# Two edits to the second pass of a binary residual block on 8 cores: column sums to TensorE, one upper half in four to GpSimd

## The chip, the cores and the metric

The kernel runs on the 8 cores of one Trainium2 chip. Each core works out 32 of the 256 output channels, for all 32 images; no core waits for another. The metric is the device time in microseconds (us) of the slowest core. Engines are named as in the profile: PE is TensorE (matmuls), PEld its weight loads, DVE is VectorE, ACT is ScalarE, POOL is GpSimd, SP is SyncE, from which the DMAs of this part are issued.

## The reference

Two binary convolutions with batch norm, a residual and a two-sided ReLU each:

```
a1  = sign(x)                              # alpha*(sign((x-beta)/alpha)+beta)
out = batchnorm(conv3x3(a1, sign_weights(w1)), g1, b1) + x
x1  = maxout(out) = pos1*relu(out) - neg1*relu(-out)
a2  = sign(x1)
out = batchnorm(conv3x3(a2, sign_weights(w2)), g2, b2) + x1
y   = maxout(out) with pos2, neg2
```

Here x is 32 x 256 x 28 x 28. A binarized weight is sign(w - mean) times a scale plus the mean, with one mean and one scale per output channel. So a convolution is the product of signs, plus the mean times a sum that all output channels share: for each output position the sum of the signs over all 256 input channels and the 3x3 box around it. Below it is called the box sum; with it go terms for the border, kept as "masks".

## The kernel before, in words

Channels are split in two halves of 128 (o = 0 lower, o = 1 upper); a plane of 784 positions is worked on as two tiles of 14 rows (r = 0, 1; 392 positions each). The first pass ends near 262 us in the profile; it leaves the first convolution of all 32 images in `conv` and is not touched by the change, but for `box_sums`, which serves both passes.

The second pass goes over the images m = 0 to 31 once, and each engine has its own program of one step per image, in an order written out by hand; semaphores tie the programs together. For one image:

- PE, `finish_spread` (L576): puts the border and box term of the first convolution into the PSUM bank `prod[:, o]` (L510). For o = 1 it first puts the upper half of x there, as a product with a float32 unit matrix (`finish_input`, L564, matmuls at L573). That saves another engine the addition of x.
- DVE, `normalize` (L1061): conv * scale + PSUM, into `late` (float32, four slots), once for each half (L1068).
- POOL, `add_input` (L1362): adds the lower half of x to `late`, in place (L1366).
- ACT, `signs2` (L765): takes sign(x1) by two activations on each half (L780, L782), upper half first.
- DVE, `larger_sign` (L1079, L1081) three images later: the larger of the two is the sign that goes on, into the padded planes `q`.
- SP: loads each half of x of image m + 3 as soon as the half of image m is used up (the third slot of `xs`), then moves the core's own 32 channels of x1 out of `late` by a DMA. SP waits in order, so a wait for one half holds back everything behind it.

Every fourth image, (m - START) % QUAD == 3 with START = 6 and QUAD = 4 (m = 1, 5, ..., 29), PE leaves the upper half out and DVE adds it into PSUM instead (`add_upper`, L1076). The remainder (m - START) % 4 is called the step below: steps 0 to 3.

The second convolution runs beside this, on groups (g) of four images, six or more images late. Per group: PE sums the signs over channels and over three rows (`channel_sums`, L496); DVE copies this 14 x 30 band from PSUM to the tile `vert` at step 1 (`copy_channel_sums2`, L1102); POOL adds three columns of it in two instructions, `hor` at step 2 (L1288) and `box` at step 3 (L1291); a step later PE puts masks and box into the group's result (`spread2`, L609, with L616 and L618). PE's products of the second convolution itself (`products2`, L602) are dealt out between these. DVE copies the group's result out of PSUM (L1096) and takes its statistics (L1119). For the last group DVE makes the two column additions itself (`last_box_sums`, L1108 and L1109). At step 0 DVE also works on the core's own x1 (`own_branch` L1087, `own_maxout` L1091).

After the last image PE finishes the products of groups 6 and 7, DVE takes the last statistics, and normalization and output of all groups follow.

Of the kernel before, what the change touches and what calls it, by code (L numbers as in the profile page):

```python
# [20 lines left out]
TAPS, KERNEL = 9, 3  # L21
# [60 lines left out]
def binary_resnet_block(nc, x, w1, w2, params, ident16, rows16, const32, out):  # L82
# [5 lines left out]
    with ctx:  # L88
# [118 lines left out]
        def band(flat, start):  # L207

            return flat[:, start:start + BAND].rearrange("p (r c) -> p r c", c=PAD_COLS)[:, :, 0:SIDE]

        def window(n, h, tap, r):
            return band(q[:, n % Q_SLOTS, :], h * PLANE + (ROWS * r + tap // KERNEL) * PAD_COLS + COL0 - 1 + tap % KERNEL)

# [42 lines left out]
        def upper_by_vector(m):  # L256

            return (m - START) % QUAD == QUAD - 1

        def chan_quad(n):  # L260

# [48 lines left out]
        fin_used = sem("fin_used")  # L310
        x_added = sem("x_added")
        upper_added = sem("upper_added")
        own_moved = [sem(f"own_moved{j}") for j in range(QUAD)]
        signs_done = sem("signs_done")
        q2_ready = sem("q2_ready")
# [41 lines left out]
        @block.sync  # L357
        def _(sp):
            part = FAN // W1_PARTS

            def load_x(n):
                sp.dma_start(xs[:, n % X_SLOTS, :, :].rearrange("p o f -> p (o f)"), x[n]).then_inc(
                    x_loaded[n % X_SLOTS], 16)

            def load_half(m, o):

                sp.dma_start(xs[:, m % X_SLOTS, o, :], x[m, :, o * PIX:(o + 1) * PIX]).then_inc(
                    half_loaded[o][m % X_SLOTS], 16)

            for o in range(HALVES):  # L370
                for c in range(W1_PARTS):
                    sp.dma_start(wraw[:, o, c * part:(c + 1) * part],
                                 w1[o * 128:(o + 1) * 128, c * part:(c + 1) * part]).then_inc(w1_loaded[o][c], 16)
            for k in range(X_SLOTS):
                load_x(k)
            sp.dma_start(w2raw, w2).then_inc(w2_loaded, 16)
            sp.dma_start(masks[:, :, :].rearrange("p a b -> p (a b)"), rows16[:, 128:128 + TILE].bitcast(fp16)).then_inc(masks_loaded, 16)
            sp.dma_start(place[:, :, 0, :], rows16[:, 128 + TILE:].bitcast(bf16).rearrange(
                "p (j m) -> p j m", j=QUAD)).then_inc(ones_loaded, 16)
            for k in range(X_SLOTS, IMAGES):  # L380

                sp.wait_ge(q_ready, k - X_SLOTS + 1)
                load_x(k)
            sp.wait_ge(q_ready, IMAGES)
            for m in range(X_SLOTS):
                for o in (1, 0):
                    load_half(m, o)

            sp.wait_ge(stat_term, IMAGES)
            sp.wait_ge(box_edged, QUADS)  # L390
            for at, lo, hi in mask_rows:
                end = at + hi - lo
                one = rows16[at:end, 128:128 + TILE].bitcast(fp16).rearrange("p (g f) -> p g f", g=1)
                sp.dma_start(box[at:end, :, :], one.to_broadcast([hi - lo, QUADS, TILE])).then_inc(mask_rows_loaded, 16)
            for m in range(IMAGES):
                g, j = m // QUAD, m % QUAD

                for o in (1, 0):
                    if o == 0:
                        sp.wait_ge(x_added, m + 1)  # L400
                    elif upper_by_vector(m):
                        sp.wait_ge(upper_added, m // QUAD + 1)
                    else:
                        sp.wait_ge(fin_term, 2 * m + 2)
                    if m + X_SLOTS < IMAGES:
                        load_half(m + X_SLOTS, o)


                sp.wait_ge(fin_used, 2 * (QUAD * g + 1) + 2)
                sp.dma_start(x1(g)[OWN * j:OWN * j + OWN, :], late[0:OWN, m % V_SLOTS, 0, :]).then_inc(own_moved[j], 16)  # L410
            for g in range(QUADS):
                sp.wait_ge(out_ready, g + 1)
                sp.dma_start(out[g], x1(g)).then_inc(out_stored, 16)
            sp.wait_ge(out_stored, 16 * QUADS)

        @block.tensor
        def _(pe):
# [158 lines left out]
            def finish_spread(m, o):  # L576
                if m == 0 and o == 0:
                    pe.wait_ge(place_ready, 2)
                    pe.wait_ge(mask_rows_loaded, 16 * len(mask_rows))
                if m == 1 and o == 0:  # L580
                    pe.wait_ge(place_ready, 3)
                if m:

                    pe.wait_ge(fin_used, 2 * m + o - 1)
                add = o == 1 and not upper_by_vector(m)
                if add and m:
                    finish_input(m)
                spread(prod[:, o, :, :], m, o, start=not add).then_inc(fin_term, 1)
# [20 lines left out]
            def spread2(g, halves=(0, 1)):  # L609
                if g == 0:  # L610
                    pe.wait_ge(masks_loaded, 16)
                pe.wait_ge(box_ready, QUADS + g + 1)
                for r in halves:
                    part = slice(64 * r, 64 * r + 64)
                    flat = masks[part, :, :].rearrange("p r c -> p (r c)")
                    nc.tensor.matmul(z2_bank(g, r)[:, 0:TILE], place2[part, :], flat, start=False, stop=False,  # L616
                                     skip_group_check=True)
                    last = nc.tensor.matmul(z2_bank(g, r)[:, 0:TILE], place2[part, :], box[part, g, :], start=False,  # L618
                                            stop=True, skip_group_check=True)
                last.then_inc(z2_done if 1 in halves else first_done, 1)  # L620

            pe.wait_ge(c16_loaded, 16)
# [70 lines left out]
        def _(act):  # L693
# [71 lines left out]
            def signs2(m):  # L765
# [6 lines left out]
                    act.wait_ge(q2_used, (m - Q_SLOTS) // QUAD + 1)  # L772
                if m >= 2:
                    act.wait_ge(q2_ready, m - 1)
                for o in (1, 0):
                    if o == 0:
                        act.wait_ge(x_added, m + 1)
                    else:
                        act.wait_ge(fin_used, 2 * m + 2)
                    nc.scalar.activation(inner(m)[:, o, :, :], late[:, slot, o, :].rearrange(rc, c=SIDE), ACT.Sign,  # L780
# [92 lines left out]
        def _(dve):  # L873
# [224 lines left out]

            def copy_channel_sums2(g):
                dve.wait_ge(chan_done, QUADS + g + 1)  # L1100
                dve.wait_ge(box_ready, QUADS + g)
                copy(vert[:, 0:BAND], term[:, 0, 0:BAND]).then_inc(chan_copied, 1)  # L1102

            def last_box_sums():

                left = COL0 - 1
                dve.wait_ge(chan_copied, 2 * QUADS)
                link(tt(hor[:, :, :], band(vert, left), band(vert, left + 1), ALU.add))  # L1108
                tt(box[:, QUADS - 1, :].rearrange(rc, c=SIDE), hor[:, :, :], band(vert, left + 2),  # L1109
                   ALU.add).then_inc(box_ready, 1)  # L1110

            def statistics2(g):
                if g < QUADS - 1:
# [91 lines left out]
            for m in range(IMAGES + 3 * QUAD):  # L1205
# [6 lines left out]
                    own_branch(g)  # L1212
                if step == 1 and 0 <= g < QUADS:
                    copy_channel_sums2(g)
                    if g == QUADS - 1:
                        last_box_sums()
                if step == 2 and 0 <= g - 1 < QUADS - 1:
                    copy_z2(g - 1)
                if m < IMAGES and upper_by_vector(m):
# [27 lines left out]
        def _(pool):  # L1247
# [21 lines left out]
                    last = copy(D2[:, at:at + hi - lo], tappart[:, 0, :, :].rearrange("p a t -> p (a t)")[:, lo:hi])  # L1269
                last.then_inc(rows_ready, 1)  # L1270

            def box_sums(k, part=None):

                g, step, left = k % QUADS, 3 * k if k < QUADS else 2 * QUADS + k - 2, COL0 - 1
                if part in (None, 0):
                    pool.wait_ge(chan_copied, k + 1)
                if k >= QUADS and part == 0:

                    pool.wait_ge(fin_term, 2 * QUAD * (k - QUADS + 1))
                if k < QUADS:  # L1280
                    tt(vert[:, 0:BAND], sums[:, 0:BAND], sums[:, PAD_COLS:PAD_COLS + BAND], ALU.add).then_inc(pool_step, 1)  # L1281
                    pool.wait_ge(pool_step, step + 1)
                    tt(vert[:, 0:BAND], vert[:, 0:BAND], sums[:, 2 * PAD_COLS:2 * PAD_COLS + BAND],
                       ALU.add).then_inc(pool_step, 1)
                    pool.wait_ge(pool_step, step + 2)
                if part in (None, 1):

                    tt(hor[:, :, :], band(vert, left), band(vert, left + 1), ALU.add).then_inc(pool_step, 1)  # L1288
                    pool.wait_ge(pool_step, step + 3)
                if part in (None, 2):  # L1290
                    tt(box[:, g, :].rearrange(rc, c=SIDE), hor[:, :, :], band(vert, left + 2),  # L1291
                       ALU.add).then_inc(box_ready, 1)

                    pool.wait_ge(box_ready, k + 1)

            def edge_values():

# [64 lines left out]
            def add_input(m):  # L1362
                slot = m % V_SLOTS
                pool.wait_ge(half_loaded[0][m % X_SLOTS], 16 * (m // X_SLOTS + 1))
                pool.wait_ge(fin_used, 2 * m + 1)
                tt(late[:, slot, 0, :], late[:, slot, 0, :], xs[:, m % X_SLOTS, 0, :], ALU.add).then_inc(x_added, 1)  # L1366

            for s in range(Q_SLOTS):
                nc.gpsimd.memset(q[:, s, :].bitcast(fp32), 0.0).then_inc(zeroed, 1)
# [14 lines left out]
            tt(edge_strip, edge_all[:, 0:2], edge_all[:, 2:4], ALU.add).then_inc(strips_ready, 1)  # L1384
            pool.wait_ge(group_done, GROUPS * IMAGES)
            nc.gpsimd.memset(D_flat, 0.0).then_inc(cleared, 1)
            for m in range(IMAGES + 3 * QUAD):
                g, step = (m - START) // QUAD, (m - START) % QUAD
                if m < IMAGES:
                    add_input(m)  # L1390
                if step and 0 <= g < QUADS - 1:
                    box_sums(QUADS + g, step - 1)
            pool.wait_ge(final_ready, 1)
            for g in LINE_BY_POOL:
                pool.wait_ge(normal_ready, ON_VECTOR.index(g) + 1)
# [81 lines left out]
```

## Time and profile before

| what | value |
|---|---|
| median of 3 runs | 438.72 us (438.64 to 438.87) |
| the profiled execution | 438.6 us |
| its span, slowest core (core 3) | 436.8 us |
| spans of all cores | 433.6 to 436.8 us |
| PE busy | 366.1 us, 84% of the span |
| DVE busy | 394.5 us, 90% |
| ACT busy | 349.4 us, 80% |
| POOL busy | 157.9 us, 36% |

The span runs from the first to the last instruction of a core; 1.8 us of the execution lie around it. A time in a row is counted from the start of the core's span. In a timeline row the first number is the start, the second the duration; "x2" is two instructions merged; a bracket at the end gives the idle time ahead of it and what ended that. An engine's next instruction can start some 0.08 us before the recorded end of the one ahead of it.

### The profile page before, as it was taken

The numbers are of one execution on the slowest core, as the hardware profiler recorded it, in microseconds if no ns is written. First come the engines' busy times: TensorE is split into PE (matmuls) and PEld (weight loads), VectorE is DVE, ScalarE is ACT, GpSimd is POOL, SyncE is SP. The second block draws the span as 40 slices with busy tenths as digits, with TensorE's granted clock in tenths as the row PEclk, the third lists the DMA queues.
The fourth block names the chain that finished last, engine by engine and source line by source line (L and its number), as shares of the span: only waits on it lengthen the run. The fifth ranks groups of instructions, "written<-read, shape, count | busy, mean of one in ns | idle before, by whom it ended". The sixth has DMA issues, their size and how long they took to land. (4 is left out here: it accounts for less than half of the span.)

```text
span 436.8 us, 8402 instructions; the slowest of 8 cores (433.6 to 436.8 us)
## 1 busy us (share of the span) xinstructions
PE 366.1 (84%) x3233; PEld 188.2 (43%) x3233; DVE 394.5 (90%) x620; ACT 349.4 (80%) x463; POOL 157.9 (36%) x184
## 2 busy tenths in 40 slices
PE   0189899899999999999999624879989989898963
PEld 0045445455555554545545312234444444444431
DVE  4579989999999999999999987599999999999686
ACT  1898988789899998989977435889889899899055
POOL 7005730440400304006052404437566475565022
PEclk9999989999999999999999965589999999999968
DMA  7978232424334233232070023767867768650006
GB/s 207 341 199 289 83 140 75 147 75 148 94 129 149 95 127 136 91 144 75 2 221 2 1 31 83 248 186 223 251 186 231 216 173 257 210 164 21 2 37 257
DMA packets 19293, 62.75 MB, mean 144 GB/s; under 512 B 3206, under 2 KB 4022, under 8 KB 19126
## 3 DMA queue, kind: packets, MB, share of 16 engines
q1 hardware_dynamic: 18678, 61.92, 44.6%
q8 instruction: 25, 0.41, 0.4%
q10 hardware_dynamic: 576, 0.30, 0.3%
q14 instruction: 14, 0.11, 0.1%
HBM read 55.79 MB, written 3.21 MB: 135 GB/s over the span
## 5 line engine op out<-in xcount | busy, mean ns | idle before, releaser
L558 PE MATMUL prod<-q,w1t 128*128 128x392 f16 (+3 forms) x1152 | 199.2, 330 | 0.7 <-ACT w1t L802 0.7
L558 PEld LDWEIGHTS prod<-q,w1t 128*128 128x128 f16 x1152 | 109.7, 98 | 83.5 <-issue 12.4
L1366 POOL TENSOR_TENSOR late<-late,xs 128x784 f32<-128x784 f32 x32 | 61.3, 1914 | 72.7 <-DVE late L1068 72.7
L780 ACT ACTIVATE q<-late,small 128x784 f16<-128x784 f32 x64 | 66.4, 1037 | 15.5 <-DVE q L1081 7.2
L1068 DVE SCALAR_TENSOR_TENSOR late<-conv,small,prod 128x784 f32<-128x784 int16 x64 | 64.9, 1020 | 8.2 <-PE prod L510 8.1
L743 ACT ACTIVATE late<-late 128x784 f32<-128x784 f32 x64 | 54.7, 855 | 18.2 <-DVE late L987 17.6
L987 DVE SCALAR_TENSOR_TENSOR late<-term,small,conv 128x784 f32<-128x784 f32 x60 | 61.7, 1028 | 6.4 <-PE term L510 6.4
L782 ACT ACTIVATE w1t<-late,small 128x784 f16<-128x784 f32 x64 | 65.9, 1029 | 0.0
L980 DVE TENSOR_TENSOR conv<-conv,late 128x1568 int16<-128x1568 int16 x64 | 65.0, 1015 | 0.1
L972 DVE SCALAR_TENSOR_TENSOR late<-late,prod 128x784 int16<-128x784 int16 x64 | 61.7, 964 | 2.9 <-ACT late L738 2.7
L738 ACT ACTIVATE late<-prod 128x784 int16<-128x784 f32 x64 | 52.5, 820 | 10.8 <-PE prod L558 10.6
L1281 POOL TENSOR_TENSOR vert<-sums 128x420 f16<-128x420 f16 x8 | 7.2, 906 | 144.4 <-ACT sums L762 144.4
L702 ACT ACTIVATE q<-xs,small 128x1568 f16<-128x1568 f32 x32 | 54.0, 1689 | 0.0
L573 PE MATMUL prod<-xs,c 128*128 128x392 f32 x96 | 44.2, 589 | 9.7 <-DVE late L1068 9.0
L602 PE MATMUL prod<-q,w2t 128*32 128x378 f16 (+3 forms) x792 | 37.7, 327 | 1.5 <-DVE conv L1096 1.5
L1081 DVE TENSOR_TENSOR q<-q,w1t 128x1568 f16<-128x1568 f16 x32 | 37.0, 1155 | 0.5 <-ACT w1t L782 0.5
L972 DVE SCALAR_TENSOR_TENSOR conv<-conv,prod 128x784 int16<-128x784 int16 x32 | 30.9, 966 | 0.3 <-ACT conv L738 0.3
L738 ACT ACTIVATE conv<-prod 128x784 int16<-128x784 f32 x32 | 26.1, 815 | 5.8 <-PE prod L558 5.3
L573 PEld LDWEIGHTS prod<-xs,c 128*128 128x128 f32 x96 | 18.7, 217 | 27.5 <-DVE late L1068 16.6
L510 PE MATMUL prod<-box,place 64*128 64x392 f16 x132 | 23.7, 369 | 7.8 <-DVE late L1068 4.0
L602 PEld LDWEIGHTS prod<-q,w2t 128*32 128x32 f16 x792 | 19.1, 96 | 14.7 <-issue 3.3
L510 PEld LDWEIGHTS prod<-box,place 64*128 64x128 bf16 x132 | 6.1, 95 | 35.4 <-issue 19.4
(222 smaller groups left out, 384.0 us busy)
## 6 DMA issues: line engine op xcount, KB each, us to landing
xs<-x SPq DMA_DIRECT2D x32, 784.0 KB, 4.4
xs<-x SPq DMA_DIRECT2D x64, 392.0 KB, 4.8
conv<-late SPq DMA_DIRECT2D x32, 98.0 KB, 4.3
out<-conv SPq DMA_DIRECT2D x8, 392.0 KB, 2.8
conv<-w SPq DMA_DIRECT2D x6, 384.0 KB, 9.0
conv<-w SPq DMA_DIRECT2D x1, 1152.0 KB, 18.6
c<-const ACTq DMA_DIRECT2D x1, 192.0 KB, 10.9
box<-rows SPq DMA_DIRECT2D x2, 85.8 KB
```

The source lines that it names most:

```text
L558: last = nc.tensor.matmul(prod[:, i, r, 0:TILE].rearrange(rc, c=SIDE)[:, part[0], part[1]], w1c[:, GROUP_CHUNKS * i + c, :], window(n, h, ...
L573: nc.tensor.matmul(prod[:, 1, r, 0:TILE], ident32, xs[:, m % X_SLOTS, 1, TILE * r:TILE * r + TILE], start=True, stop=False)
L602: last = nc.tensor.matmul(z2_bank(g, r)[OWN * j:OWN * j + OWN, 0:TILE].rearrange(rc, c=SIDE)[:, part[0], part[1]], w2t[:, h, tap, :], wind ...
L738: nc.scalar.activation(to.rearrange("p (r c) -> p r c", r=2), prod[:, i, :, 0:TILE], ACT.Copy, scale=1.0 / PACK).then_inc(upper_ready, 1)
L743: nc.scalar.activation(z[:, o, :], z[:, o, :], ACT.Square, accum_out=zsq[:, o, n:n + 1]).then_inc(squared, 1)
L780: nc.scalar.activation(inner(m)[:, o, :, :], late[:, slot, o, :].rearrange(rc, c=SIDE), ACT.Sign, bias=bias_sign[:, o:o + 1], scale=scale_ ...
L782: last = nc.scalar.activation(other_sign[:, m % 2, o * PIX:(o + 1) * PIX], late[:, slot, o, :], ACT.Sign, bias=bias_sign[:, o:o + 1], scal ...
L972: stt(to.rearrange("p (r c) -> p r c", r=2), up.rearrange("p (r c) -> p r c", r=2), -PACK, prod[:, i, :, 0:TILE], ALU.mult, ALU.add).then_ ...
L980: tt(whole, whole, hl[:, n % 2, i - 1, :, :].rearrange("p o f -> p (o f)"), ALU.add).then_inc(ready, 1)
L987: stt(z[:, o, :].rearrange("p (r c) -> p r c", r=2), stat_bank(n)[:, :, 0:TILE], boxval[:, o:o + 1], conv[:, n, o, :].rearrange("p (r c) - ...
L1068: stt(late[:, slot, o, :].rearrange("p (r c) -> p r c", r=2), conv[:, m, o, :].rearrange("p (r c) -> p r c", r=2), scale[:, o:o + 1], prod ...
L1366: tt(late[:, slot, 0, :], late[:, slot, 0, :], xs[:, m % X_SLOTS, 0, :], ALU.add).then_inc(x_added, 1)
```

## The change

Two edits in the second pass.

1. Column sums. POOL's two additions per group and DVE's two for the last group go. PE multiplies the band of row sums three times, shifted by one column each time, where it multiplied the finished box once: three matmuls for one, in each of the two tiles. As the band is now read by PE, it has two buffers, `vert` and `sums` in turn; DVE's copy into one waits for PE's use of the band two groups earlier in place of POOL's box.
2. Upper halves. For images of step 1 (m = 3, 7, ..., 31) PE leaves out the float32 products of x. POOL adds the upper half to `late` as well, behind the lower half of the same image. For these images ACT and SP take the lower half first and then wait for POOL's second addition (`upper_summed`).

```diff
+        def row_sums(g):
+            return sums if g % 2 else vert
+        def upper_by_pool(m):
+            return (m - START) % QUAD == 1
 # SP
-                for o in (1, 0):
+                for o in (0, 1) if upper_by_pool(m) else (1, 0):
                     if o == 0:
                         sp.wait_ge(x_added, m + 1)
                     elif upper_by_vector(m):
                         sp.wait_ge(upper_added, m // QUAD + 1)
+                    elif upper_by_pool(m):
+                        sp.wait_ge(upper_summed, m // QUAD + 1)
 # PE
-                add = o == 1 and not upper_by_vector(m)
+                add = o == 1 and not upper_by_vector(m) and not upper_by_pool(m)
...
-                pe.wait_ge(box_ready, QUADS + g + 1)
+                pe.wait_ge(chan_copied, QUADS + g + 1)
+                rows3 = row_sums(g)
                 for r in halves:
...
-                    last = nc.tensor.matmul(z2_bank(g, r)[:, 0:TILE], place2[part, :], box[part, g, :], start=False,
-                                            stop=True, skip_group_check=True)
+                    for right in range(KERNEL):
+                        last = nc.tensor.matmul(z2_bank(g, r)[:, 0:TILE].rearrange(rc, c=SIDE), place2[part, :],
+                                                band(rows3[part, :], COL0 - 1 + right), start=False,
+                                                stop=right == KERNEL - 1, skip_group_check=True)
 # ACT
-                for o in (1, 0):
+                for o in (0, 1) if upper_by_pool(m) else (1, 0):
                     if o == 0:
                         act.wait_ge(x_added, m + 1)
+                    elif upper_by_pool(m):
+                        act.wait_ge(upper_summed, m // QUAD + 1)
 # DVE
             def copy_channel_sums2(g):
                 dve.wait_ge(chan_done, QUADS + g + 1)
-                dve.wait_ge(box_ready, QUADS + g)
-                copy(vert[:, 0:BAND], term[:, 0, 0:BAND]).then_inc(chan_copied, 1)
-            def last_box_sums():
...
+                if g < 2:
+                    dve.wait_ge(box_ready, QUADS)
+                else:
+                    dve.wait_ge(z2_done, g - 1)
+                copy(row_sums(g)[:, 0:BAND], term[:, 0, 0:BAND]).then_inc(chan_copied, 1)
 # POOL, in add_input(m), behind the lower half
+                if upper_by_pool(m):
+                    pool.wait_ge(half_loaded[1][m % X_SLOTS], 16 * (m // X_SLOTS + 1))
+                    pool.wait_ge(fin_used, 2 * m + 2)
+                    tt(late[:, slot, 1, :], late[:, slot, 1, :], xs[:, m % X_SLOTS, 1, :],
+                       ALU.add).then_inc(upper_summed, 1)
...
-            for m in range(IMAGES + 3 * QUAD):
-                g, step = (m - START) // QUAD, (m - START) % QUAD
-                if m < IMAGES:
-                    add_input(m)
-                if step and 0 <= g < QUADS - 1:
-                    box_sums(QUADS + g, step - 1)
+            for m in range(IMAGES):
+                add_input(m)
```

## Rows read from the trace of the kernel before

**Rows 1.** Spans and mean granted TensorE clock of two cores.

```profile
core 3: 436.8 us, clock 0.946
core 7: 436.2 us, clock 0.955
```

**Rows 2.** Busy time by stretch, core 3: PE, PEld, DVE, ACT, POOL, clock, DMA.

```profile
300.00:400.00 100.00, 93.48 (x1344) 43.83 (x1342) 99.97 (x115) 89.59 (x95) 60.87 (x37) 1.00 0.66 196
```

**Rows 3.** DVE timeline of core 3, images 19 to 21 of the second pass.

```profile
344.17 0.97 DVE L1081 TENSOR_TENSOR q<-q,w1t 128x1568 f16<-128x1568 f16 x1
...
346.00 0.58 DVE L1102 CAST vert<-term 128x420 f16<-128x420 f32 x1
...
347.44 1.48 DVE L1081 TENSOR_TENSOR q<-q,w1t 128x1568 f16<-128x1568 f16 x1
348.84 1.02 DVE L1068 SCALAR_TENSOR_TENSOR late<-conv,small,prod 128x784 f32<-128x784 int16 x1
...
351.67 1.08 DVE L1081 TENSOR_TENSOR q<-q,w1t 128x1568 f16<-128x1568 f16 x1
352.67 1.02 DVE L1068 SCALAR_TENSOR_TENSOR late<-conv,small,prod 128x784 f32<-128x784 int16 x1
...
356.37 1.00 DVE L1081 TENSOR_TENSOR q<-q,w1t 128x1568 f16<-128x1568 f16 x1
```

**Rows 4.** POOL timeline of the same stretch.

```profile
346.22 1.86 POOL L1366 TENSOR_TENSOR late<-late,xs 128x784 f32<-128x784 f32 x1 [2.81 <-DVE late L1068]
350.03 1.89 POOL L1366 TENSOR_TENSOR late<-late,xs 128x784 f32<-128x784 f32 x1 [1.95 <-DVE late L1068]
351.88 1.57 POOL L1288 TENSOR_TENSOR hor<-vert 128x392 f16<-128x392 f16 x1
...
355.67 0.87 POOL L1291 TENSOR_TENSOR box<-hor,vert 128x392 f16<-128x392 f16 x1
```

**Rows 5.** ACT timeline of the same stretch: the signs of image 19 begin.

```profile
349.00 1.04 ACT L780 ACTIVATE q<-late,small 128x784 f16<-128x784 f32 x1
```

**Rows 6.** The loads of halves of x (L367) from 265 to 400 us.

```profile
DMA to landing us min/median/max: 3.2/4.6/7.0
```

**Rows 7.** DVE timeline of core 3, images 3 to 6.

```profile
276.42 1.02 DVE L1068 SCALAR_TENSOR_TENSOR late<-conv,small,prod 128x784 f32<-128x784 int16 x1
279.15 1.03 DVE L1068 SCALAR_TENSOR_TENSOR late<-conv,small,prod 128x784 f32<-128x784 int16 x1 [1.71 <-PE prod L510]
...
283.72 1.03 DVE L1068 SCALAR_TENSOR_TENSOR late<-conv,small,prod 128x784 f32<-128x784 int16 x1 [1.71 <-PE prod L510]
...
285.55 1.02 DVE L1068 SCALAR_TENSOR_TENSOR late<-conv,small,prod 128x784 f32<-128x784 int16 x1
...
291.62 1.03 DVE L1068 SCALAR_TENSOR_TENSOR late<-conv,small,prod 128x784 f32<-128x784 int16 x1 [0.73 <-PE prod L510]
```

**Rows 8.** PE and POOL timelines of core 3, images 3 and 4.

```profile
280.28 2.95 PE L573 MATMUL prod<-xs,c 128*128 128x392 f32 x4 [0.85 <-DVE late L1068]
...
277.59 1.84 POOL L1366 TENSOR_TENSOR late<-late,xs 128x784 f32<-128x784 f32 x1 [3.60 <-DVE late L1068]
```

**Rows 9.** DVE timeline of core 7, images 5 and 6.

```profile
283.95 1.02 DVE L1068 SCALAR_TENSOR_TENSOR late<-conv,small,prod 128x784 f32<-128x784 int16 x1
...
291.15 1.03 DVE L1068 SCALAR_TENSOR_TENSOR late<-conv,small,prod 128x784 f32<-128x784 int16 x1 [1.87 <-PE prod L510]
```

**Rows 10.** Busy time by stretch, core 7, columns as in Rows 2.

```profile
286.00:290.00 4.00, 4.00 (x25) 1.66 (x16) 3.29 (x4) 4.00 (x6) 2.07 (x2) 0.50 0.35 76
```

**Rows 11.** The chain that ended last, core 3: start, duration, what.

```profile
401.42 3.12 PE prod L602 x67
...
406.95 0.17 PE prod L618 x2
...
413.90 0.18 PE prod L618
```

**Rows 12.** The page's group of the float32 products of x, all 24 images.

```profile
L573 PE MATMUL prod<-xs,c 128*128 128x392 f32 x96 | 44.2, 589 | 9.7 <-DVE late L1068 9.0
```

More of the change, by code:

```diff
@@ L312, in binary_resnet_block @@
         upper_added = sem("upper_added")
+        upper_summed = sem("upper_summed")
         own_moved = [sem(f"own_moved{j}") for j in range(QUAD)]
@@ L1100, in copy_channel_sums2 @@
                 dve.wait_ge(chan_done, QUADS + g + 1)
-                dve.wait_ge(box_ready, QUADS + g)
-                copy(vert[:, 0:BAND], term[:, 0, 0:BAND]).then_inc(chan_copied, 1)
-            def last_box_sums():
[L1106 to L1110, printed above, removed]
+                if g < 2:
[3 more added lines that the diff above has]
+                copy(row_sums(g)[:, 0:BAND], term[:, 0, 0:BAND]).then_inc(chan_copied, 1)
             def statistics2(g):
@@ L1214, in _ @@
                     copy_channel_sums2(g)
-                    if g == QUADS - 1:
-                        last_box_sums()
                 if step == 2 and 0 <= g - 1 < QUADS - 1:
@@ L1270, in rows2, with box_sums @@
                 last.then_inc(rows_ready, 1)
[L1272 to L1294, printed above, removed]
+            def box_sums(g):
+                left = COL0 - 1
+                pool.wait_ge(chan_copied, g + 1)
+                tt(vert[:, 0:BAND], sums[:, 0:BAND], sums[:, PAD_COLS:PAD_COLS + BAND], ALU.add).then_inc(pool_step, 1)
+                pool.wait_ge(pool_step, 3 * g + 1)
+                tt(vert[:, 0:BAND], vert[:, 0:BAND], sums[:, 2 * PAD_COLS:2 * PAD_COLS + BAND],
+                   ALU.add).then_inc(pool_step, 1)
+                pool.wait_ge(pool_step, 3 * g + 2)
+                tt(hor[:, :, :], band(vert, left), band(vert, left + 1), ALU.add).then_inc(pool_step, 1)
+                pool.wait_ge(pool_step, 3 * g + 3)
+                tt(box[:, g, :].rearrange(rc, c=SIDE), hor[:, :, :], band(vert, left + 2), ALU.add).then_inc(box_ready, 1)
+                pool.wait_ge(box_ready, g + 1)
             def edge_values():
```

## The prediction

> **What bounds the kernel now.** I read the spans first, then busy time by stretch, then the timelines of the engines that share data, and the chain last. Core 3 is the slowest, 436.8 us, with core 7 at 436.2 [rows 1]; the execution took 438.6, so 1.8 lie around the span, and the median of the runs shown, 438.72, is 0.1 above it. All sums below start from 438.6. In the second pass from 300 to 400 us DVE is busy 99.97 of 100 us, PE 93.5, ACT 89.6, POOL 60.9, at full clock (1.00) [rows 2]. So DVE sets the pace, and the reader is to see in its timeline that no row there carries a bracket with idle time [rows 3]. Time taken from PE or POOL in this stretch gives nothing by itself; time added to DVE counts in full.
>
> Ahead of it, up to 291.62, DVE does wait for PE: 1.71, 1.71 and 0.73 us on core 3 [rows 7]. Behind it, from 401.42 to 414.08, the chain lies on PE alone [rows 11].
>
> **What the rows say of DVE and POOL together.** `larger_sign` (L1081) takes 0.97 us when POOL is idle, but 1.48 and 1.08 beside POOL's add [rows 3]. The add of image 19 ends at 346.22 + 1.86 = 348.08 and L1081 at 347.44 + 1.48 = 348.92, that is 0.84 later; the add of image 20 ends at 351.92 and L1081 at 352.75, 0.83 later [rows 3, 4]. L1081 makes hardly any progress until POOL is done. It holds the other way too: `hor`, dispatched at 351.88, ends at 353.45, 0.70 behind the end of L1081, and lasts 1.57 where its sister `box` needs 0.87 [rows 4]. So the two exclude each other, and in this place the DVE instruction, which had waited longer, went ahead of POOL's next one. `normalize` (L1068), with one input from PSUM, keeps its 1.02 beside the add at 350.03 [rows 3, 4].
>
> The Trainium skill has this in "SBUF — State Buffer", section "Who interferes with whom": a VectorE instruction with two SBUF inputs and a GpSimd instruction that reads SBUF lock each other out, and the one issued later waits for the whole of the other. By proportional sharing instead of a lock, the add moved here would cost DVE half as much or so; the trace agrees with the lock (0.84 and 0.83 behind the end).
>
> **Edit 2 in the steady stretch.** Take image 19. Its lower add still ends at 348.08, L1081 of image 17 still at 348.92. The new upper add is dispatched just behind the first, as `hor` was at 351.88, and so waits for L1081: it needs 1.86 less what passes before it touches data, 0.17 (0.87 - 0.70 of the two sisters), so 1.69, and ends at 350.6. The lower add of image 20, which began at 350.03, now begins there and ends near 352.45 instead of 351.92. L1081 of image 18, dispatched at 351.67, then ends at 352.45 + 0.83 = 353.3 instead of 352.75: DVE loses 0.53. The next L1081 (356.37) lasts 1.00, 0.03 over the free 0.97, for the end of `box` at 356.54; with `box` gone that returns. Net 0.5 us per group on the engine that sets the pace. It holds for images 7, 11, ..., 27: six groups, 3.0 us. Behind image 31 no lower add follows that could be pushed back, so I count nothing. What the edit takes away, PE's products of x, at most 44.2/24 = 1.84 us per image [rows 12], lies beside a full DVE and is worth nothing here.
>
> Three waits are added. ACT begins the signs of image 19 at 349.00 [rows 5], now with the lower half; two activations of some 0.95 each bring it to 350.9, when the upper half has been ready 0.3 us. That is close, but ACT has 10.4 us in 100 to spare [rows 2], and DVE wants these signs only at 356.37: nothing. SP issues the load of the upper half of image 22 at 350.6, no longer while PE works on image 19; it lands 4.6 later (median; 7.0 at worst) [rows 6], so at 355.2 to 357.6. PE needs it behind the last `normalize` of image 21, which stands directly ahead of 356.37 [rows 3], so not before 356.9. At the median it is hidden; a worst landing costs up to 0.7 in that group. Behind it in SP's queue stand the move of x1 and the loads of image 23, all wanted later. On POOL, the lower add of image 20 is behind the new one; that is the 0.53 above.
>
> **Edit 1 in the steady stretch.** It adds four matmuls per group at 0.17 to 0.18 [rows 11], 0.35 to 0.7 us, into a PE that is relieved of more than that per group; nothing. DVE's copy (L1102) does not wait now (no bracket at 346.00) [rows 3], and its new wait, for PE's use of the band two groups back, is over a group earlier. POOL's `hor` and `box` are gone, which is in the account above.
>
> **The start.** For image 3 PE's products go, and `normalize` of its upper half follows the lower at 277.4 instead of 279.15 [rows 7]. The gain is eaten by the lock: L1081 stands next, at 278.3, beside POOL's add until 279.43 [rows 8], and ends at 280.27; POOL's new add runs from there to 281.96, the lower add of image 4 to about 283.8. PE's products for image 4 start 0.1 behind `normalize` of image 3, at 278.5 instead of 280.28, and the upper `normalize` of image 4 stands 3.44 behind that (283.72 - 280.28) [rows 7, 8], at 281.9. The L1081 behind it, at 282.9, waits for POOL until 283.8 and ends at 284.6. So image 5 starts at 284.55 instead of 285.55: -1.0 on core 3. On core 7 image 5 starts at 283.95 now [rows 9], because PE there is not in the way; it meets the same POOL work and would start at 284.55 as well, +0.6. From there to the upper half of image 6 it takes 6.07 on core 3 (291.62 - 285.55) and 7.20 on core 7 (291.15 - 283.95), where the clock is at 0.50, the lower level of 1.2 GHz, from 286 to 290 [rows 10]. Kept as they are, core 3's base becomes 435.8 and core 7's 436.8. The slowest core counts: 0.0 against today's 436.8. The ends are -1.8 (DVE's whole first wait returns on all cores that decide) and +0.6. I take 0.0, which is the nearest to rows of both cores.
>
> **The tail.** PE sets the chain from 401.42, and the matmuls of L618 stand on it three times: 0.17 for both tiles of group 6 together, and a single tile of group 7 twice, the last at 0.18 [rows 11]. Each gets two more: 0.34 + 0.36 + 0.36 = 1.06; if the two tiles of group 6 run one after the other, 1.4. `last_box_sums` goes from DVE, off this chain. I take 1.0; its lower end is 0.7, should one of the three be covered.
>
> **Sum.** 438.6 + 3.0 (six groups) + 0.0 (start) + 1.0 (tail) = 442.6 us. With the ends of start and tail and 0.4 to 0.6 per group, this case's own range is 440.5 to 443.9.
>
> **Rivals.**
> 1. *Not slower: the stretched L1081 comes from POOL's fp16 additions alone.* `hor` overlaps the L1081 of 1.08 us. Then dropping `hor` and `box` returns 0.11 + 0.03 per group, some 0.9 in six, the new add costs DVE nothing, the start is down to core 7's (436.2, so -0.6), and the tail costs 1.0: 438.1. It decides if L1081 beside two adds in a row is as short as now. Against it: the 1.48 row, where POOL ran nothing but an add. Chance 0.13.
> 2. *PE sets the pace.* Its 93.5% speak for it. Then each group would return up to 1.84 - 0.35 = 1.5, six groups 9.0, less the tail: 430.6. Against it: no DVE row from 300 to 400 waits. Chance 0.05.
> 3. *POOL keeps the lock for its second add.* Then L1081 of image 17 waits 1.86 longer in each of seven groups, and what follows no longer collides more than now: 438.6 + 13.0 + 1.0 = 452.6. Against it: `hor` at 351.88 yielded. Chance 0.04.
> 4. *PE's clock falls.* Core 7 shows it: granted clock 0.50 at 286 to 290, and DVE then waits 1.87 for PE [rows 9, 10], after a stretch in which PE had had less to do than core 3's. Six such waits: 438.6 + 11.2 + 1.0 = 450.8. Against it: PE keeps over 80% busy here. Chance 0.05.
>
> The Trainium skill backs rival 4 in "TensorE: Matmul & The Clock Gate", section "HAM oscillation — how this bites in real kernels": idle gaps between bursts of matmuls let the clock fall back, and it is paid for again each time. Core 7's rows agree; in the steady stretch no run here shows it.
>
> **Chances.** Forecast 0.69; the four rivals 0.13, 0.05, 0.04, 0.05; 0.04 for a mix of 1 and the forecast near 439.5. About 0.2%, 0.9 us, is what a measurement of this kernel can tell from no change. Faster holds rival 2, and half of rival 1: 0.12. Same holds the other half and half of the mix: 0.09. Slower: 0.79. The range runs from 437.6, which takes in nearly all of rival 1, to 443.9; outside stay rivals 2 to 4 and a few hundredths.
>
> **What would show it.** Right: the L1081 two rows behind a step-2 `normalize` lasts 1.6 instead of 1.08 in each of six groups, the L1081 at step 3 lasts 0.97, DVE still has no idle rows, and between the copy at step 2 of the last group and the last statistics (L1119) lie 13.7 us instead of 12.7. Wrong: L1081 unchanged beside two adds; DVE waiting for PE; a granted clock under 1.00 from 300 to 400; image 5 starting earlier than 284.

## The result, and the profile after

The changed kernel took 444.45 us (median of 4 runs, 443.3 to 445.03) against 438.68 beside it: a ratio of 1.0129, 95% interval 1.0111 to 1.0146. It is slower by 5.8 us. A second series, on chip 2, gave 443.08 against 437.65, 1.0116 (1.0086 to 1.0147). The forecast was 442.6 with a range to 443.9: the sign was right, the amount 1.85 us short and the time outside the range. The ratios here and below compare executions in the faster of the chip's two states; the one execution in the slower state, 475.94 us in the run of edit 1 alone, is left out of them.

The profiled execution took 443.92 us. Its slowest core is now core 1, and the spans of the cores run from 438.5 to 442.1 (columns as in [rows 1]):

```profile
core 0: 440.6 us, clock 0.952
core 1: 442.1 us, clock 0.945
```

In the steady stretch of core 1 (the view and columns of [rows 2]) DVE is as full as before, PE down from 93.5 to 84.9, at full clock:

```profile
300.00:400.00 100.00, 84.87 (x1306) 40.38 (x1310) 99.97 (x111) 86.36 (x92) 56.81 (x28) 1.00 0.67 199
```

The lock between DVE and POOL is there as worked out. These are the DVE rows that answer to [rows 3], for the same images 19 to 21, core 1; L1097 is `larger_sign`, L1084 `normalize` in the new line count:

```profile
347.38 0.58 DVE L1121 CAST sums<-term 128x420 f16<-128x420 f32 x1
...
348.82 1.47 DVE L1097 TENSOR_TENSOR q<-q,w1t 128x1568 f16<-128x1568 f16 x1
350.22 1.02 DVE L1084 SCALAR_TENSOR_TENSOR late<-conv,small,prod 128x784 f32<-128x784 int16 x1
...
353.05 1.67 DVE L1097 TENSOR_TENSOR q<-q,w1t 128x1568 f16<-128x1568 f16 x1
...
358.33 0.96 DVE L1097 TENSOR_TENSOR q<-q,w1t 128x1568 f16<-128x1568 f16 x1
```

And POOL beside them, answering to [rows 4]; L1368 is the new add:

```profile
347.60 1.86 POOL L1364 TENSOR_TENSOR late<-late,xs 128x784 f32<-128x784 f32 x1 [2.80 <-DVE late L1084]
349.42 2.61 POOL L1368 TENSOR_TENSOR late<-late,xs 128x784 f32<-128x784 f32 x1
351.99 1.89 POOL L1364 TENSOR_TENSOR late<-late,xs 128x784 f32<-128x784 f32 x1
```

The new add is dispatched at 349.42 and lasts 2.61 instead of 1.86, because it waits for the `larger_sign` that ends at 350.29. It ends at 352.03; the next lower add then ends at 353.88, and the second `larger_sign` at 354.72, 0.84 behind it. That instruction now lasts 1.67 where it lasted 1.08; the third is down from 1.00 to 0.96.

To compare all cores I cut the pass at marks of the DVE timeline. The start runs from the first `normalize` to the first copy of row sums, the steady stretch from there to the seventh copy (six groups), the tail from the end of the copy of group 5's result to the start of the last statistics.

| stretch, us | before, 8 cores | changed, 8 cores |
|---|---|---|
| first `normalize` to first copy of row sums (start) | 27.37 to 29.20 | 27.98 to 29.14 |
| first to seventh copy (steady) | 102.13 to 102.23 | 105.32 to 105.37 |
| tail | 12.73 to 12.77 | 13.79 to 13.84 on six cores, 15.15 and 15.17 on two |

The steady stretch gives +3.2 and the tail +1.07 on most cores, but +2.4 on two of them, and core 1 is one of the two. What happened there stands in the chain that ended last, core 1 (columns of [rows 11]):

```profile
404.38 4.48 PE prod L613 x46
...
411.27 0.52 PE prod L631 x6
...
416.11 0.52 PE term L631 x3
...
418.94 0.54 PE prod L631 x3
```

The three groups of L631 (the former L618) cost 0.52 to 0.54 where they cost 0.17 to 0.18, as forecast. But the first block of products, 3.12 in [rows 11], takes 4.48. The busy time by stretch says why (columns of [rows 2]); the first row is core 1, the second core 0:

```profile
404.00:406.00 2.00, 1.62 (x24) 0.77 (x28) 2.00 (x3) 2.00 (x3) 1.08 (x1) 0.50 0.00 0
404.00:406.00 2.00, 2.00 (x52) 1.28 (x48) 2.00 (x3) 2.00 (x3) 0.58 (x1) 1.00 0.10 25
```

Core 1 was granted 0.50, the lower level of 1.2 GHz, core 0 the full 2.4. Ahead of the block PE had idled 2.69 us on core 1. In the kernel before it was 1.51 us ahead of the same block (core 3). The PE rows, before and changed:

```profile
401.42 3.12 PE L602 MATMUL prod<-q,w2t 128*32 128x392 f16 x72 [1.51 <-DVE conv L1096]
...
404.38 4.48 PE L613 MATMUL prod<-q,w2t 128*32 128x392 f16 x72 [2.69 <-DVE conv L1112]
```

### The profile page after: what moved, and what is told of

Read it like the earlier page. It is cut to its first block and busy times, and to the rows that moved or that the text cites. A ratio compares the mean times of both kernels' runs of the same rounds, so it can differ in the third digit from the quotient of the medians.

```text
span 442.1 us, 8387 instructions; the slowest of 8 cores (438.5 to 442.1 us)
## 1 busy us (share of the span) xinstructions
PE 357.9 (81%) x3233; PEld 185.0 (42%) x3233; DVE 399.2 (90%) x618; ACT 349.0 (79%) x463; POOL 160.9 (36%) x178
## 5 line engine op out<-in xcount | busy, mean ns | idle before, releaser
L1084 DVE SCALAR_TENSOR_TENSOR late<-conv,small,prod 128x784 f32<-128x784 int16 x64 | 64.8, 1019 | 6.5 <-PE prod L521 6.4
L1097 DVE TENSOR_TENSOR q<-q,w1t 128x1568 f16<-128x1568 f16 x32 | 41.9, 1311 | 0.5 <-ACT w1t L798 0.5
L613 PE MATMUL prod<-q,w2t 128*32 128x378 f16 (+3 forms) x792 | 39.1, 336 | 2.7 <-DVE conv L1112 2.7
L584 PE MATMUL prod<-xs,c 128*128 128x392 f32 x64 | 30.4, 606 | 11.4 <-DVE late L1084 11.4
L584 PEld LDWEIGHTS prod<-xs,c 128*128 128x128 f32 x64 | 12.7, 220 | 23.2 <-DVE late L1084 16.5
```

Of the source, the lines that this page charges most:

```text
L613: last = nc.tensor.matmul(z2_bank(g, r)[OWN * j:OWN * j + OWN, 0:TILE].rearrange(rc, c=SIDE)[:, part[0], part[1]], w2t[:, h, tap, :], wind ...
L1084: stt(late[:, slot, o, :].rearrange("p (r c) -> p r c", r=2), conv[:, m, o, :].rearrange("p (r c) -> p r c", r=2), scale[:, o:o + 1], prod ...
```

## The experiments

The theory: DVE pays for the lock, waiting behind POOL's adds (+3.2), PE pays for six more matmul steps in the tail (+1.07), and PE's clock falls in the tail on some cores because the removal of image 31's products leaves PE idle there (+1.36 on such a core). The rivals are in the expectations.

**Edit 1 alone.** No image's upper half goes to POOL.

```diff
         def upper_by_pool(m):
-            return (m - START) % QUAD == 1
+            return False
```

> Edit 1 alone: no image's upper half goes to GpSimd. Lock theory (VectorE pays for GpSimd's adds, and TensorE's six extra matmul steps lengthen the tail): first to seventh copy of row sums (VectorE) stays near 102.0 us against 102.2 before and 105.3 with both edits; from the last copy of group 5 to the last statistics 13.8 us on all eight cores, with 1.5 us of TensorE idle ahead and full clock; time 0.9 above before, 439.6. Rival (the fp16 box sums on GpSimd were what stretched VectorE): 101.3 and a time of 438.8. Rival (the runs of short matmuls lower the clock in the tail): 15.2 us there on some cores, 441.

Measured: 439.23 against 437.76, ratio 1.0034 (1.0021 to 1.0046). Steady 101.74 to 101.81 on all cores, tail 13.80 to 13.84 on all eight. The DVE and PE timelines of core 4:

```profile
351.05 1.05 DVE L1097 TENSOR_TENSOR q<-q,w1t 128x1568 f16<-128x1568 f16 x1
...
355.72 0.97 DVE L1097 TENSOR_TENSOR q<-q,w1t 128x1568 f16<-128x1568 f16 x1
```

```profile
400.61 3.13 PE L613 MATMUL prod<-q,w2t 128*32 128x392 f16 x72 [1.09 <-DVE conv L1112]
```

`larger_sign` at step 3 keeps 1.05 of its 1.08 us without any box sum on POOL, so the fp16 additions were not what stretched it; 0.4 us came back in six groups, 0.2 more than I had put down. The six matmul steps cost 1.07 in the tail at full clock. The two together make +0.7, which is also what lies between the profiled executions, 439.28 here and 438.6 for the kernel before. Beside this run the kernel before took 437.76, so that the time is +1.5; of that series there is no trace, and the other 0.8 stays open.

**Edit 2 alone.** POOL keeps the column sums and takes the upper halves as well (the lines of edit 2 on the kernel before, nothing else).

```diff
+        def upper_by_pool(m):
+            return (m - START) % QUAD == 1
...
-                add = o == 1 and not upper_by_vector(m)
+                add = o == 1 and not upper_by_vector(m) and not upper_by_pool(m)
```

> Edit 2 alone: GpSimd keeps the column sums and also adds the upper half of every fourth image. Lock theory: 105.3 us or a little more (to 106.2, as the box addition now meets larger_sign at step 3) between the first and the seventh copy; the tail 12.7 us where the clock stays up and 14.1 where TensorE's longer idle time ahead of it (2.7 us) lets it fall; time 442.5 to 444. Rival (it takes both edits together to slow VectorE): 102.2 and 438.7.

Measured: 443.58 against 437.76, ratio 1.013 (1.0097 to 1.0162). Steady 105.82 to 105.93. Tail 12.81 to 12.83 on six cores, 14.41 and 15.57 on two. Core 3, one of these, DVE and then PE:

```profile
351.43 1.66 DVE L1090 TENSOR_TENSOR q<-q,w1t 128x1568 f16<-128x1568 f16 x1
...
356.71 1.00 DVE L1090 TENSOR_TENSOR q<-q,w1t 128x1568 f16<-128x1568 f16 x1
```

```profile
402.94 5.93 PE L609 MATMUL prod<-q,w2t 128*32 128x392 f16 x72 [3.10 <-DVE conv L1105]
```

So edit 2 carries the whole loss of the steady stretch by itself, and the low clock in the tail too: there it comes without a single added matmul, after 3.1 us of idle time. In this run the clock also fell once in the steady stretch on every core (granted 0.98 over 300 to 400 on seven of them). It cost next to nothing there: DVE waited for PE 0.81 and 0.27 us on core 4 and 0.16 at most on any other, and the stretch is of one length on all within 0.11.

**Both edits, image 31 on PE.**

```diff
-            return (m - START) % QUAD == 1
+            return (m - START) % QUAD == 1 and m < IMAGES - 1
```

> Both edits, but image 31 keeps its upper half on TensorE. Idle theory (the clock falls in the tail because TensorE, without image 31's products, idles 2.7 us instead of 1.5 ahead of it): idle 1.5 us, the tail 13.8 us on all eight cores, none at 15.2, the stretch before unchanged at 105.3; time about 443.0, 1.4 below the changed kernel. Rival (the clock falls because TensorE is less busy through the whole pass, 85% instead of 93%): some cores still show 15.2 us, time 444.4.

Measured: 442.04 against 437.76, ratio 1.0095 (1.0077 to 1.0113). Steady 105.33 to 105.36, tail 13.80 to 13.84 on all eight cores, and PE idles 1.1 us ahead of it (I had said 1.5). PE of core 0:

```profile
404.05 3.12 PE L613 MATMUL prod<-q,w2t 128*32 128x392 f16 x72 [1.11 <-DVE conv L1112]
```

PE is as idle from 300 to 400 as in the changed kernel (84.90 of 100 us busy on core 0), and the clock stays full in the tail; so the rival of the whole pass falls.

**Idle time or the add?** POOL adds image 31's upper half as in the changed kernel, and PE does the products of image 31 too, into a bank that its next matmul overwrites.

```diff
-                if add and m:
+                if (add and m) or (o == 1 and m == IMAGES - 1):
                     finish_input(m)
```

> Both edits, GpSimd adds image 31's upper half as in the changed kernel, but TensorE does the float32 products of image 31 too, into a bank that the next matmul overwrites: work with no use, only to keep TensorE busy ahead of the tail. Idle theory: idle 1.1 us instead of 2.7 ahead of the tail, 13.8 us for the tail on all eight cores, time 443.0, as with image 31 on TensorE. Rival (what brings the lower clock is GpSimd's add of image 31 or VectorE's later copies): idle 1.1 us, yet 15.2 us on some cores, time 444.4.

Beside it on the same chip ran the changed kernel once more.

> The changed kernel once more, beside the run above on the same chip. Idle theory: two or three of eight cores show a tail near 15.2 us after an idle time of 2.7 us, the others 13.8; time 444.4, 1.4 over the run above. Rival: the two kernels take the same time.

Measured: 442.57 (1.0111, 1.0095 to 1.0127) with the useless products, 443.08 (1.0116, 1.0086 to 1.0147) without. In the profiles the difference is plain: with them the tail is 13.80 to 13.84 on all eight cores, without them it is 15.14 to 15.19 on three (cores 2, 5 and 7) and 13.80 to 13.84 on five. PE of core 0 with the useless products, then core 7 and core 0 of the changed kernel:

```profile
404.14 3.12 PE L613 MATMUL prod<-q,w2t 128*32 128x392 f16 x72 [1.09 <-DVE conv L1112]
```

```profile
404.44 4.45 PE L613 MATMUL prod<-q,w2t 128*32 128x392 f16 x72 [2.68 <-DVE conv L1112]
...
402.80 3.15 PE L613 MATMUL prod<-q,w2t 128*32 128x392 f16 x72 [2.68 <-DVE conv L1112]
```

Giving PE work restores the clock with POOL's add in place, so it is the idle time and not the add. The clock does not fall on every core: core 0 has the same 2.68 and keeps the clock. In time the two kernels stand only 0.5 apart, inside their intervals, where I had said 1.4: the tails show the effect, the times of this pair do not. A core with a low clock counts only where it is also the last one.

Counted over all ten profiles, those of the runs below included, by what PE idled ahead of that block:

| kernel | idle ahead, us | cores of 8 with the longer block |
|---|---|---|
| before; the order alone | 1.5 | 0, 0 |
| edit 1 alone; image 31 on PE; useless products | 1.1 | 0, 0, 0 |
| both mends | 1.1 (0.6 and 0.95 on two cores) | 0 |
| changed, first and second series | 2.7 | 2, 3 |
| both edits, `larger_sign` later | 2.7 (2.45 on one core) | 3 |
| edit 2 alone | 3.1 | 2 |

That is 10 of 32 cores after 2.45 us or more, and none of 48 after 1.5 or less.

**Both edits, `larger_sign` later.** At step 3 DVE does it behind the lower `normalize`.

```diff
+                behind = step == 3 and m < IMAGES
-                if 0 <= m - 3 < IMAGES:
+                if 0 <= m - 3 < IMAGES and not behind:
                     larger_sign(m - 3)
                 if m < IMAGES:
                     normalize(m, 0)
+                if 0 <= m - 3 < IMAGES and behind:
+                    larger_sign(m - 3)
```

> Both edits, but at step 3 VectorE does larger_sign behind the lower normalize instead of ahead of it, so that GpSimd's pushed-back add is over by then. Lock theory: that larger_sign falls from 1.65 to 0.97 us, 0.66 per group, six groups: 101.4 us between first and seventh copy instead of 105.3; time 4.0 below the changed kernel, 440.4, the tail as it was. Rival (VectorE loses the time elsewhere, to TensorE or a load): 105.3 and 444.4.

Measured: 438.34 against 437.76, ratio 1.0013 (1.0002 to 1.0023), 10 runs. I had said 440.4, 4.0 below the changed kernel, and 101.4 in the steady stretch. Steady 100.97 to 101.03 on six cores, 102.07 on two; the start is shorter too, 26.9 to 28.1 where the changed kernel had 28.0 to 29.1. Tail 13.80 to 13.82 on five cores, 15.2 to 15.5 on three. DVE and POOL of core 2:

```profile
350.21 0.97 DVE L1097 TENSOR_TENSOR q<-q,w1t 128x1568 f16<-128x1568 f16 x1
```

```profile
348.21 1.88 POOL L1367 TENSOR_TENSOR late<-late,xs 128x784 f32<-128x784 f32 x1
350.43 2.46 POOL L1367 TENSOR_TENSOR late<-late,xs 128x784 f32<-128x784 f32 x1 [0.35 <-DVE late L1084]
```

With the same instructions in another order the 1.67 is back at 0.97; now POOL waits (2.46 for 1.86), which nobody needs. The steady stretch is shorter than before the change. That settles the lock as the cause of the 3.2 us.

On the two cores with 102.07, cores 1 and 3, PE's clock falls once more just inside the steady stretch, and DVE waits for PE. Busy time by stretch of core 1 and core 4 (columns of [rows 2]), then DVE of core 1:

```profile
292.00:300.00 8.00, 7.57 (x88) 3.11 (x91) 6.42 (x7) 6.69 (x8) 6.67 (x4) 0.79 0.56 167
292.00:300.00 8.00, 7.61 (x122) 3.61 (x124) 7.88 (x9) 7.43 (x9) 8.00 (x4) 1.00 0.62 188
```

```profile
296.70 1.03 DVE L1084 SCALAR_TENSOR_TENSOR late<-conv,small,prod 128x784 f32<-128x784 int16 x1 [0.95 <-PE prod L521]
298.37 1.03 DVE L1084 SCALAR_TENSOR_TENSOR late<-conv,small,prod 128x784 f32<-128x784 int16 x1 [0.64 <-PE prod L521]
```

**Both mends together**: this order, and image 31 on PE.

> Both edits, image 31 on TensorE, and larger_sign behind the lower normalize at step 3: the two mends together. If the lock and the idle TensorE are the two causes and independent: 101.0 us between first and seventh copy, the tail 13.8 on all eight cores, time 1.4 below the run with the behind order alone, 436.9, some 0.2% under before. Rival (the shorter pass leaves TensorE idle in another place, and the clock falls there): 15.2 us tails remain, 438.3.

Measured: 437.74 against 438.76, ratio 0.9972 (0.996 to 0.9983). Tail 13.80 to 13.84 on all eight cores; steady 100.96 to 101.01 on seven, 102.05 on one (core 0, where DVE again waits for PE, 0.63 and 0.94). Each mend does its part beside the other, so the two causes act apart. The 0.3% is not what the two edits are worth: the order at step 3 helps the kernel before as well, as the next run shows.

**The order alone, neither edit**, at steps 2 and 3.

```diff
+                behind = step in (2, 3) and m < IMAGES
```

(the other lines as above)

> The kernel before, without either edit, but at steps 2 and 3 VectorE does larger_sign behind the lower normalize. Lock theory: both larger_sign instructions that stand beside GpSimd's adds (1.48 and 1.08 us) fall to 0.97, and the one at step 0 (1.00) with them: 0.68 per group, so 98.1 us between the first and the seventh copy of row sums instead of 102.2, the tail 12.7; time 4.2 below before, 433.6 against 437.8. Rival (TensorE, busy 93.5% before, becomes the bound once VectorE needs less): 100 us or more there, VectorE rows that wait for TensorE, 435.5 or later.

Measured: 434.98 against 438.76, ratio 0.9907 (0.9891 to 0.9922): faster than both kernels. Steady 98.49 to 98.51 on seven cores, 99.56 on one (core 7, where DVE waits for PE 0.30 and 0.63 more, soon after a clock of 0.50 from 284 to 288); tail 12.73 to 12.77. DVE of core 6, the three `larger_sign` of [rows 3] in their new places, and its busy time by stretch (columns of [rows 2]):

```profile
346.58 0.96 DVE L1081 TENSOR_TENSOR q<-q,w1t 128x1568 f16<-128x1568 f16 x1
...
350.29 0.96 DVE L1081 TENSOR_TENSOR q<-q,w1t 128x1568 f16<-128x1568 f16 x1
...
353.94 0.96 DVE L1081 TENSOR_TENSOR q<-q,w1t 128x1568 f16<-128x1568 f16 x1
```

```profile
300.00:390.00 90.00, 87.19 (x1248) 40.83 (x1250) 89.89 (x108) 83.73 (x90) 57.84 (x35) 1.00 0.70 215
```

I had said 98.1 and 433.6, that is 4.2 below the kernel before; measured are 3.8, against 438.76 beside it. The missing 0.4 us lies mostly in the first group, where a `larger_sign` of 1.53 still meets `box` and DVE waits 0.36 for PE: that group gained 0.37, the other five 0.66 each. PE is busy 87.2 of 90 us and still does not bound. On the same chip both edits with both mends took 437.74, 2.8 us more; the two edits with the order at both steps were not tried. DVE meets the lock in one more place, which no version was meant to change: `own_maxout` (L1091) takes 1.69 at 307.74 on core 6 and ends 0.84 behind POOL's add, and takes 1.04 where POOL is idle (core 3 of the kernel before, at 405.94).

## Why the prediction was right and where it failed

- **What bounds.** DVE, as read: 99.97 of 100 us busy before and after, and PE's relief gave nothing while DVE was full.
- **The lock.** 0.53 forecast for the second `larger_sign`, less 0.03 for the third, six times: 3.0. Measured: 1.67 - 1.08 = 0.59, less 0.04, and 3.2 over the stretch. In the first of the six groups that `larger_sign` was 2.03 already and went to 2.60. The order at the lock, DVE's waiting instruction ahead of POOL's next one, held in every group, and each pushed `larger_sign` ended 0.83 or 0.84 behind the end of the add, as in the kernel before. The Trainium skill's rule ("SBUF — State Buffer", section "Who interferes with whom"), that the one issued later waits for the whole of the other, was borne out by this.
- **The waits added** for ACT, SP and POOL cost nothing visible: DVE shows no idle row from 300 to 400 on core 1.
- **The start.** 0.0 forecast. Image 5 starts at 284.30 on core 1 (forecast 284.55, on a core whose pass begins 0.15 later), and the slowest core takes 29.11 to the first copy where the slowest took 29.17. The lock does eat the gain, in the two `larger_sign` of 1.96 and 1.73 (0.97 each on core 3 before). Then the second part of the account comes in: from image 5 to the upper half of image 6 it took 7.12, near core 7's 7.20 and not core 3's 6.07, with PE at 0.50 from 284 to 291.

```profile
278.07 1.96 DVE L1097 TENSOR_TENSOR q<-q,w1t 128x1568 f16<-128x1568 f16 x1
...
282.64 1.73 DVE L1097 TENSOR_TENSOR q<-q,w1t 128x1568 f16<-128x1568 f16 x1
284.30 1.02 DVE L1084 SCALAR_TENSOR_TENSOR late<-conv,small,prod 128x784 f32<-128x784 int16 x1
...
291.42 1.03 DVE L1084 SCALAR_TENSOR_TENSOR late<-conv,small,prod 128x784 f32<-128x784 int16 x1 [1.78 <-PE prod L521]
```

- **The tail: the step that failed.** 1.0 forecast, with 1.4 as its upper end; 1.07 on six cores and 2.4 on two, one of them the last. The matmul count was right; the clock of the chain was taken as full because [rows 11] ran at full clock, and the first block, 3.12 there, stood in the sum as unchanged. It took 4.48 on core 1. I had written that PE's products, taken away, lie "beside a full DVE" and are worth nothing. For image 31 that is not so: nothing follows that would fill PE, it idles 2.69 us instead of 1.51, and on some of eight cores the tail then begins at 1.2 GHz. Rival 4 had the mechanism (a lighter PE, a lower clock) with six times in the steady stretch, where it did not happen in any core of the changed kernel (granted clock 1.00 from 300 to 400), and not in the tail, where the chain is PE's alone. Other versions show such a fall in the steady stretch, once on a core and never six times, at up to 1.1 us. Why some cores fall after the same idle time and others do not stays open. The Trainium skill's account of idle gaps ("TensorE: Matmul & The Clock Gate", section "HAM oscillation — how this bites in real kernels") agrees with the tail of two cores (0.50 granted on core 1); on the other six the clock stayed at 1.00 after the same gap.
- **The sum.** 3.2 + 1.07 + 1.36 = 5.6. The medians stand 5.8 apart, the two profiled executions 5.3 (443.92 and 438.6). Without the clock it is 4.3; the versions without the idle time lie 4.3 and 4.9 above the kernel before beside them, where the forecast was 4.0. So the 1.36 is sure for a core and its tail, and less so for the median, which it reaches only when such a core is the last.
- **The range.** The ends that the prediction names (0.4 to 0.6 per group, -1.8 to +0.6, 0.7 to 1.4) add up to 439.9 and 444.2, not to 440.5 and 443.9. The measured 444.45 lies above either.

## What to carry to other kernels

When work moves to GpSimd, ask which VectorE instruction with two SBUF inputs stands beside it, and follow the push: the new add only waited itself, and the add behind it held VectorE up. Look at the order before moving work: the order alone was worth 0.9% here, and both edits with both mends were 0.6% slower than that. When matmuls are taken from TensorE ahead of a chain that it carries alone, count the idle time that this leaves, on the slowest of all cores and not on a typical one.

## What the runs showed of the hardware that I had not expected

The granted clock in the tail differs between cores with the same idle time: 2.68 us ahead of the block on core 0 and core 7 of one execution, 3.15 and 4.45 us for the block. The start of the pass shows a like split. In the version with the order alone the cores end between 428.2 and 433.1 us, with 25.9 to 29.1 for the start, which is 3.2 of the 4.8 us between the two cores below. Core 0 (433.1) and core 5 (428.3), busy time by stretch (columns of [rows 2]):

```profile
274.00:284.00 10.00, 8.18 (x20) 2.66 (x20) 6.11 (x7) 7.63 (x9) 4.29 (x2) 0.51 0.73 242
274.00:284.00 10.00, 6.19 (x45) 2.57 (x46) 9.67 (x11) 9.21 (x11) 6.75 (x3) 1.00 0.94 275
```

On core 0 DVE is busy 6.11 of these 10 us, on core 5 9.67. From the two starts, 29.1 and 25.9, I estimate that a start at full clock on all cores would be worth some 3 us; that was not tried, and that the clock alone makes this difference is not shown.
